# A graph transformer on one core: layer 2's first five groups read a second table, and the last chunk but one is packed before the last groups

## Chip, cores and metric

The kernel runs on one core of a Trainium2 chip as one program in one launch. The metric is the device time in microseconds (us) of one execution. Engines: TensorE (PE), VectorE (DVE), ScalarE (ACT), GpSimd (POOL), SyncE (SP), and the 16 DMA engines that move what SP and POOL order.

## What is computed

A normalised and rectified node matrix x (3125 x 128) goes through two layers of graph attention over 103,125 edges, the 3125 self loops among them. Cut to what matters:

```python
for l in range(2):
    xn = layernorm(x, ln1[l])
    xp = xn + (xn @ Wpos[l] + bpos[l] + deg[:, None] * Wdeg[l] + bdeg[l])
    q, k, v = (xp @ W + b for W, b in qkv[l])              # 8 heads of 16
    att = clip((q[dst] * k[src]).sum(head) / 4, -50, 50)
    alpha = softmax of att over the edges with the same dst
    x = x + segment_sum(v[src] * alpha, dst) @ Wo[l] + bo[l]
    x = x + gelu(layernorm(x, ln2[l]) @ W1[l] + b1[l]) @ W2[l] + b2[l]
return x_in + x
```

## The kernel before

Nodes stand in 25 blocks of 128, edges (sorted by destination) in 806 tiles of 128. Four tiles make a group: 202 groups a layer (`GROUPS`), of which the first six are seams with two one-hot matrices instead of one. The keys and values of a layer lie in a table in HBM, `kv_table[l]`, a row of 256 floats a node. A group goes through these steps:

- POOL gathers the k|v rows of each tile's sources with one indirect DMA a tile (L804), 128 rows of 1 KB, into `kvr`, a ring of eight groups. The ring's place comes free when DVE has made the messages of the group eight before.
- ACT builds the one-hot matrix of the destinations (`edge_spread`, L1282 and L1286), PE spreads q by it (`edge_q`, L1082) into bank 2, which has one buffer, so that a group's `edge_q` waits for the product of the group before.
- DVE multiplies k by q (L1678), sums by head, clips; ACT takes the exponential; DVE makes the messages (L1700); PE sums them by destination (`edge_sum`, L1095) and DVE adds the sum to `agg` (L1709).

Each layer is a loop over slots s, the same on every engine: in slot s stand group s and the dense steps that fall due. The 25 blocks are cut into nine chunks (seven of three blocks, two of two). When the edges of chunk c's nodes are done, at slot `BASE[c]`, its dense chain begins, one step in a given slot behind it: normalise (L1545), transpose (`turn`, L984), output projection (L1018), add to x (L1551), LayerNorm 2, feed-forward (L1026, Gelu on ACT L1241, L1039), LayerNorm 1, q|k|v of the next layer (L993; for the last chunk L1002 and L1007), `qkv_out` on DVE (L1570; last chunk L1581, L1585), and the store of the k|v half into `kv_table[l + 1]` by SP (L691). The last two chunks, 7 and 8, begin in slots 195 and 203, the last group is 201; so the last chunk's chain runs with no group beside it. For chunk 7 (`LATE`) tables `LATE_*` give other slots, counted from the last chunk's begin. POOL's first gather of layer 2 (`g == 0`) waits for the stores of the last two chunks. `rel_rows` (L637) loads the edge data that ACT makes one-hots of, on SP's queue; every load waits until the one-hots of two loads before are made.

Of the kernel before, what the change touches and what calls it, by code (L numbers as in the profile page):

```python
# [33 lines left out]
P = 128  # L34
# [7 lines left out]
G = 4  # L42
# [95 lines left out]
LATE_DVE = {DVE_LN2: -5, DVE_Y: 1, DVE_LN1: 5, DVE_QKV: 12, DVE_SCORES: 13, DVE_LOOP: 15}  # L138
LATE_PE = {PE_LN2: -4, PE_FF: -3, PE_FF + 1: -2, PE_Y: -1, PE_LN1: 5, PE_QKV: 9}
LATE_ACT = {ACT_STD2: -6, ACT_LN2: -4, ACT_FF: -3, ACT_FF + 1: -2, ACT_STD1: 2, ACT_LN1: 5, ACT_Q: 13, ACT_LOOP: 14}  # L140
LATE_SP = {SP_OUT: 6, SP_TABLE: 13}
# [4 lines left out]
def parts_at(s, late):  # L146

    for c in range(NCH) if s < GROUPS else reversed(range(NCH)):
        at = s - BASE[c]
        if c == LATE:  # L150
            moved = [part for part, slot in late.items() if BASE[-1] + slot == s]
            at = moved[0] if moved else -1 if at in late else at
        yield c, at
# [56 lines left out]
def turn_numbers():  # L210
# [28 lines left out]
    for phase in range(1, L + 1):  # L239
        for s in range(SLOTS):  # L240
            for c in range(NCH):
# [14 lines left out]
                if phase < L:  # L256
                    if at == PE_LN1:
                        use(phase, c, "ln1", a)
                    elif at == PE_QKV and c == NCH - 1:
                        use(phase, c, "p0", 5)  # L260
                        use(phase, c, "p1", 7)
                        use(phase, c, "pq", b)
                    elif at == PE_QKV:
                        use(phase, c, "p0", a)
                        use(phase, c, "p1", b)
                    elif at == PE_QKV + 1 and CHUNKS[c][1] == 3:
                        use(phase, c, "p2", a)
    return turns
# [5 lines left out]
def build(nc, x_in, src_flat, src_tiles, dst_tiles, dst_last, weights, out):  # L274
    with ExitStack() as ctx:
# [8 lines left out]
        kv_table = [nc.dram_tensor(f"kv_table{l}", [NP, KV], F32, kind="Internal").ap() for l in range(L)]  # L284
        rel_table = nc.dram_tensor("rel_table", [SC * P, P], BF16, kind="Internal").ap()
# [29 lines left out]
        loop_kv = sb("loop_kv", [P, 2, CB, KV])  # L315
        x_nat = sb("x_nat", [P, BLOCKS, D])
# [98 lines left out]

        s_x = [sem(f"s_x_in{k}") for k in range(X_LOADS)]
# [80 lines left out]
        s_table = [sem(f"s_table{u}") for u in range(2)]  # L497
        s_loop_att = sem("s_loop_att")
# [106 lines left out]
        def _(sp):  # L605
# [37 lines left out]
            rel_rows(1)  # L643

# [38 lines left out]

            def store_table(l, c):

                b0, nb = CHUNKS[c]
                blocks = read_perm(ENG.SP, b0, nb)
                table = kv_table[l].rearrange("(b p) c -> p b c", p=P)
                for j, b in enumerate(blocks):
                    sp.wait_ge(*read(l, c, f"p{j}"))  # L690
                    sp.dma_start(table[:, bass.ds(b, 1), :], qkv[:, buffer(l, c), j:j + 1, D:3 * D]).then_inc(s_table[buffer(l, c)], 16)  # L691
# [12 lines left out]
            for l in range(L):  # L704
                for s in range(SLOTS):
# [3 lines left out]
                    if (l, s) == (0, 2 * BODY):  # L709
                        load_x0()  # L710
                    for c, at in parts_at(s, LATE_SP):
# [9 lines left out]
        def _(pool):  # L721
# [70 lines left out]
            for n in range(L * GROUPS):  # L792
# [3 lines left out]
                elif g == 0:  # L796
                    for u in range(2):
                        c = NCH - 1 - u
                        pool.wait_ge(s_table[buffer(l, c)], stored(l, c))
                if n >= RING:  # L800
                    pool.wait_ge(s_msg, n - RING + 1)
                for j in range(gathers(n)):
                    step = row_of(n, at_begin=True) + j
                    pool.indirect_dma_start(kvr[:, n % RING, j, :], None, kv_table[l], bass.IndirectOffsetOnAxis(ap=srcidx[:, step:step + 1], axis=0)).then_inc(s_kv[n % RING], 16)  # L804

        @program.tensor
        def _(pe):
# [235 lines left out]
            def dense_parts(phase, s):  # L1043

                for c, at in parts_at(s, LATE_PE):
# [39 lines left out]

            def edge_sum(n):
# [13 lines left out]
            for l in range(L):  # L1100
                if l:
                    pe.wait_ge(s_q, l * NCH)
# [13 lines left out]
        def _(act):  # L1116
# [126 lines left out]
            def dense_parts(phase, s):  # L1243

                for c, at in parts_at(s, LATE_ACT):
# [41 lines left out]

            def edge_exp(n):
# [7 lines left out]

            edge_spread(0)
# [3 lines left out]
            for l in range(L):  # L1301
                for s in range(SLOTS):
                    n = l * GROUPS + s
                    if s < GROUPS:
                        edge_exp(n)
                        if s + 2 < GROUPS:
                            edge_spread(n + 2)
                    dense_parts(l + 1, s)
                    if l + 1 < L and s - BASE[-1] in ACT_NEXT:
# [3 lines left out]
        def _(dve):  # L1313
# [62 lines left out]
            def place_steps():  # L1376
# [8 lines left out]
                dve.wait_ge(s_const, CONSTS)  # L1385

# [172 lines left out]
            def qkv_out(phase, c, j):  # L1559
# [3 lines left out]
                if j == 0:  # L1563
# [3 lines left out]
                    if c >= 2:  # L1567
                        dve.wait_ge(s_table[buffer(phase, c)], stored(phase, c - 2))
                r = CHUNKS[c][0] + j
                dve.scalar_tensor_tensor(out=qkv[:, buffer(phase, c), j, :], in0=u_deg[:, phase, :], scalar=deg[:, 1, r:r + 1], in1=bank[k][:, 0:3 * D], op0=ALU.mult, op1=ALU.add).then_inc(s_read[k], 1)  # L1570

            def qkv_out_last(phase, c):
# [4 lines left out]
                dve.wait_ge(s_table[buffer(phase, c)], stored(phase, c - 2))  # L1577
                for j in range(nb):
# [48 lines left out]
            def dense_parts(phase, s):  # L1627

                for c, at in parts_at(s, LATE_DVE):
# [42 lines left out]

            def edge_prod(n):

                dve.wait_ge(s_kv[n % RING], landed(n))
                dve.wait_ge(s_qe, n + 1)
# [34 lines left out]
            def edge_iteration(n):  # L1711
# [12 lines left out]
                add(1)  # L1724
                edge_att(n)
# [103 lines left out]
```

## Time and profile before

| | |
|---|---|
| runs of the kernel | 2794.82, 2804.16, 2808.82 us; median 2804.16 |
| the profiled execution | 2801.51 us, span 2799.8 us |
| busy share of the span | PE 61%, DVE 61%, POOL 56%, ACT 34% |
| mean granted TensorE clock | 0.673 of full speed |

No engine is busy for more than 61% of the span, so the time lies in waits between them; the chain of waits and the timelines tell which. A timeline row gives the start, the duration, engine, line and operation, and in brackets how long the engine stood idle before it and what released it. "remote" is what the profile writes where it found no releaser on this core. Between the layers POOL has no gathers for 56.41 us, the only long pause of its kind.

### The profile page before, as it was taken

The page shows a single profiled execution, that of the slowest core. Times are in us where ns is not written, and L with a number is a line of the kernel's source. Part 1 is how long each engine was busy: PE and PEld are TensorE (multiplying, and loading weights), DVE is VectorE, ACT ScalarE, POOL GpSimd, SP SyncE. Part 2 cuts the span into 40 slices and gives each one's busy share as a digit, 9 for nine tenths or more (in the row PEclk, how much of TensorE's full clock was granted, in tenths as well). Part 3 has the DMA queues.
Part 4 walks back from the last instruction along what each step waited for, and adds up shares of the span by engine and source line. Part 5 has one row for each costly group of instructions (what it writes and reads, how often), then busy time and mean ns, then how long its engine had stood idle before and what let it go on. Part 6 is the DMA issues. An engine that isn't in the chain of part 4 may idle for free.

```text
span 2799.8 us, 32409 instructions
## 1 busy us (share of the span) xinstructions
PE 1706.9 (61%) x8227; PEld 1479.7 (53%) x8227; DVE 1711.9 (61%) x5103; ACT 941.3 (34%) x2179; POOL 1568.4 (56%) x1669
## 2 busy tenths in 40 slices
PE   5655656566565666665773556666566666556666
PEld 4345545555455555554653555555555555555555
DVE  9355666666566656656673556565566556565656
ACT  7122233242424243232442223323242324223244
POOL 5436655556555655556516656655656565555651
PEclk8776576676767676566676656656675667666577
DMA  2434333333333333333313333333333333333330
GB/s 68 135 108 137 115 116 110 110 116 107 97 113 96 107 105 109 95 105 109 106 44 111 105 105 106 112 105 99 110 107 109 94 110 103 108 99 107 106 108 23
DMA packets 123504, 289.29 MB, mean 103 GB/s; under 512 B 31524, under 2 KB 57056, under 8 KB 123328
## 3 DMA queue, kind: packets, MB, share of 16 engines
q0 software_dynamic: 77824, 212.31, 25.9%
q1 hardware_dynamic: 45504, 74.92, 8.0%
q8 instruction: 76, 1.25, 0.2%
q14 instruction: 100, 0.82, 0.1%
HBM read 275.44 MB, written 8.38 MB: 101 GB/s over the span
## 4 chain that ended last, share of the span: by engine, by line
another core or an unknown queue 30%; DVE 29%; PE 17%; issue 17%; ACT 5%; DVEq 2%; DMA 0%; SPq 0%; POOL 0%; ACTq 0%
DVE agg L1709 11%; PE bank L1082 8%; PE bank L1095 5%; DVE prod L1678 3%; DVE onehot L1670 3%; DVE kvr L1325 2%; ACT onehotT L1286 2%; ACT apart L1282 2%; DVEq L594 2%; DVE attc L1694 1%; DVE msg L1700 1%; DVE att L1683 1%; DVE attnan L1688 1%; PE bank L1039 1%
## 5 line engine op out<-in xcount | busy, mean ns | idle before, releaser
L804 POOL DMA_INDIRECT kvr<-kv_table,srcidx x1612 | 1526.8, 947 | 1141.5 <-DVE msg L1700 605.7
L1082 PE MATMUL bank<-q,onehotT 128*128 x3320 | 714.0, 384 | 677.3 <-ACT onehotT L1286 280.6
L1082 PEld LDWEIGHTS bank<-q,onehotT 128*128 128x128 f32 x3320 | 622.8, 280 | 786.5 <-issue 782.8
L1095 PE MATMUL bank<-msg,onehot 128*128 128x136 f32 x3320 | 739.8, 393 | 350.7 <-DVE msg L1700 317.2
L1095 PEld LDWEIGHTS bank<-msg,onehot 128*128 128x128 f32 x3320 | 670.3, 290 | 389.4 <-DVE msg L1700 353.0
L1709 DVE TENSOR_TENSOR agg<-agg,bank 128x136 f32 x1624 | 470.0, 289 | 652.1 <-remote 603.2
L1292 ACT ACTIVATE bank<-attc 128x32 f32<-128x32 f32 x404 | 81.2, 201 | 1648.5 <-DVE attc L1694 1335.7
L1678 DVE TENSOR_TENSOR prod<-kvr,bank 128x512 f32<-128x512 f32 x404 | 275.0, 681 | 172.7 <-remote 97.2
L1282 ACT ACTIVATE apart<-relT,minus_p 128x512 bf16<-128x512 bf16 x416 | 293.8, 706 | 3.2 <-DMA relT<-rel_table 2.8
L1670 DVE TENSOR_TENSOR onehot<-bank,rel 128x512 f32<-128x512 f32 x416 | 282.5, 682 | 0.2
L1700 DVE TENSOR_TENSOR msg<-kvr,bank 128x512 f32<-128x512 f32 x404 | 273.8, 678 | 2.8 <-ACT bank L1292 2.8
L1683 DVE TENSOR_REDUCE att<-prod 128x32 f32<-128x512 f32 x404 | 272.9, 676 | 0.1
L1286 ACT ACTIVATE onehotT<-apart 128x512 f32<-128x512 bf16 x416 | 261.8, 629 | 13.1
L1551 DVE TENSOR_TENSOR x<-x,bank 128x384 f32<-128x384 f32 (+1 forms) x36 | 18.9, 524 | 142.6 <-remote 60.2
L1689 DVE TENSOR_SCALAR attc<-att 128x32 f32<-128x32 f32 x404 | 94.0, 233 | 0.0
L1295 ACT ACTIVATE msg<-attc 128x32 f32<-128x32 f32 x404 | 86.0, 213 | 0.0
L1039 PE MATMUL bank<-w,hT 128*128 128x128 f32 x400 | 74.7, 340 | 8.9 <-issue 8.9
L1694 DVE COPY_PREDICATED attc<-attnan,zeros 128x32 f32<-128x32 uint8 x404 | 75.0, 186 | 0.0
L1688 DVE TENSOR_TENSOR attnan<-att 128x32 uint8<-128x32 f32 x404 | 74.0, 183 | 0.1
L1039 PEld LDWEIGHTS bank<-w,hT 128*128 128x128 f32 x400 | 63.0, 237 | 16.4 <-issue 12.6
L1292 ACT ACT_TABLE_LOAD x51 | 65.4, 1283 | 0.9
L1026 PE MATMUL bank<-xnT,w 128*128 128x384 f32 (+1 forms) x144 | 59.8, 549 | 0.7 <-ACT xnT L1219 0.7
(217 smaller groups left out, 888.8 us busy)
## 6 DMA issues: line engine op xcount, KB each, us to landing
relT<-rel_table SPq DMA_DIRECT2D x104, 512.0 KB
kvr<-kv_table,srcidx POOLq DMA_INDIRECT x1612
loop_kv<-kv_table SPq DMA_DIRECT2D x25, 128.0 KB
kv_table<-qkv SPq DMA_DIRECT2D x25, 128.0 KB
kv_table<-onehot SPq DMA_DIRECT2D x8, 256.0 KB, 2.2
w<-weights SPq DMA_DIRECT2D x2, 840.0 KB, 7.4
loops<-x_in SPq DMA_DIRECT2D x5, 320.0 KB, 5.4
q<-qkv SPq DMA_DIRECT2D x25, 64.0 KB
```

The source lines that it names most:

```text
L804: pool.indirect_dma_start(kvr[:, n % RING, j, :], None, kv_table[l], bass.IndirectOffsetOnAxis(ap=srcidx[:, step:step + 1], axis=0)).then_ ...
L1039: mm = pe.matmul(o, hT[:, f, j * P:(j + 1) * P], w[l][:, W_2 + f * D:W_2 + (f + 1) * D], start=False, stop=f == FC - 1)
L1082: mm = pe.matmul(bank[2][:, j * D:(j + 1) * D], onehotT[:, m % OHT, j, :], q[:, bass.ds(ranks[j + h], 1), :].rearrange("p a c -> p (a c)") ...
L1095: mm = pe.matmul(sum_ps(n, k), onehot[:, m % OH, j, :], msg[:, n % 2, j, :], start=(m, j) == of[0], stop=(m, j) == of[-1])
L1282: act.activation(apart[:], relT[:, m // BODY % 2, r, :], ACT.Abs, bias=minus_p[:]).then_inc(s_apart, 1)
L1286: act.activation(onehotT[:, m % OHT, :, :].rearrange("p j e -> p (j e)"), apart[:], ACT.Relu, bias=1.0, scale=-1.0).then_inc(s_ohT, 1)
L1292: act.activation(ex[:, 0:t * H], attc[:, n % 2, 0:t * H], ACT.Exp).then_inc(s_ex, 1)
L1670: dve.tensor_tensor(onehot[:, m % OH, :, :], iota_ps.unsqueeze(1).broadcast_to([P, G, P]), rel[:, row:row + G].unsqueeze(2).broadcast_to([ ...
L1678: dve.tensor_tensor(prod[:, 0:t, :], kvr[:, n % RING, 0:t, 0:D], bank[2][:, 0:t * D].rearrange("p (j c) -> p j c", c=D), ALU.mult).then_in ...
L1683: dve.tensor_reduce(att[:, n % 2, 0:t * H], prod[:, 0:t, :].rearrange("p j (h d) -> p (j h) d", d=HD), AX, ALU.add).then_inc(s_att, 1)
L1700: dve.tensor_tensor(by_head(msg[:, n % 2, 0:t, 0:D]), by_head(kvr[:, n % RING, 0:t, D:KV]), ex[:, 0:t * H].rearrange("p (j h) -> p j h", h ...
L1709: dve.tensor_tensor(target, target, sum_ps(n, j), ALU.add).then_inc(s_agg, 1)
```

## The change

A second table, `early_table`, gets the same rows as layer 2's table for the chunks 0 to 7, and zeros for the two blocks of the last chunk. The first five groups of layer 2 are gathered from it, without waiting for the last chunk. What their edges lack, the rows of the last chunk, PE makes from `qkv` in SBUF by one-hot products (`edge_patch`: for each tile two matmuls of 256 columns) and DVE adds to `kvr` (`add_patch`). The ten one-hot matrices for it are built by ACT in layer 1 (`patch_onehot`), from source numbers that SP loads. From group 5 on layer 2 reads `kv_table[1]` as before. Chunk 7's dense chain is packed into slots 195 to 200, in both layers; a step may now stand at the slot's beginning, middle or end (PRE, MID, POST).

```diff
-LATE_DVE = {DVE_LN2: -5, DVE_Y: 1, DVE_LN1: 5, DVE_QKV: 12, DVE_SCORES: 13, DVE_LOOP: 15}
-LATE_PE = {PE_LN2: -4, PE_FF: -3, PE_FF + 1: -2, PE_Y: -1, PE_LN1: 5, PE_QKV: 9}
...
-LATE_SP = {SP_OUT: 6, SP_TABLE: 13}
+LATE_DVE = {DVE_NORM: (-8, POST), DVE_O: (-7, MID), DVE_LN2: (-7, POST), DVE_Y: (-4, MID), DVE_LN1: (-4, POST), DVE_QKV: (-3, MID),
+            DVE_SCORES: (13, POST), DVE_LOOP: (15, POST)}
+LATE_PE = {PE_OUT: (-8, POST), PE_O: (-7, PRE), PE_LN2: (-7, POST), PE_FF: (-6, PRE), PE_FF + 1: (-6, POST), PE_Y: (-5, POST),
+           PE_LN1: (-4, POST), PE_QKV: (-3, PRE)}
...
+LATE_SP = {SP_OUT: (-3, POST), SP_TABLE: (-3, POST)}
+EARLY = 5
...
                 for j, b in enumerate(blocks):
                     sp.wait_ge(*read(l, c, f"p{j}"))
+                    if c < NCH - 1:
+                        sp.dma_start(early[:, bass.ds(b, 1), :], qkv[:, buffer(l, c), j:j + 1, D:3 * D]).then_inc(s_early[buffer(l, c)], 16)
...
                 elif g == 0:
+                    pool.wait_ge(s_zeroed, 16 * len(LAST_BLOCKS))
+                    for c in (NCH - 3, NCH - 2):
+                        pool.wait_ge(s_early[buffer(l, c)], stored(l, c))
+                elif l and g == EARLY:
                     for u in range(2):
                         c = NCH - 1 - u
                         pool.wait_ge(s_table[buffer(l, c)], stored(l, c))
+                table = early_table if l and g < EARLY else kv_table[l]
...
+            def edge_patch(n):
+                l, g = step_of(n)
+                c = NCH - 1
+                for k in range(len(LAST_BLOCKS)):
+                    pe.wait_ge(*read(l, c, f"p{k}"))
+                pe.wait_ge(s_hot, (g + 1) * len(LAST_BLOCKS))
+                for half in range(2):
+                    claim(l, g, f"patch{half}")
+                    for j in range(2 * half, 2 * half + 2):
+                        o = use(l, g, f"patch{half}")[:, j % 2 * KV:(j % 2 + 1) * KV]
+                        for k, b in enumerate(LAST_BLOCKS):
+                            rows = min(P, N - b * P)
+                            mm = pe.matmul(o, hot[g * len(LAST_BLOCKS) + k][0:rows, j * P:(j + 1) * P], qkv[0:rows, buffer(l, c), k, D:3 * D], start=k == 0, stop=k == len(LAST_BLOCKS) - 1)
+                    mm.then_inc(full(l, g, f"patch{half}")[0], 1)
...
+                    edge_patch(l * GROUPS)
                     pe.wait_ge(s_q, l * NCH)
...
+                    dense_parts(l + 1, s, PRE)
                     if s + 1 < GROUPS:
                         edge_q(n + 1)
+                    if l and s + 1 < EARLY:
+                        edge_patch(n + 1)
                     if 1 <= s <= GROUPS:
                         edge_sum(n - 1)
                     dense_parts(l + 1, s)
...
+                act.activation(patch_apart[:], srcT, ACT.Abs, bias=patch_bias[:, k:k + 1]).then_inc(s_patch_apart, 1)
+                act.wait_ge(s_patch_apart, m + 1)
+                act.activation(hot[m], patch_apart[:], ACT.Relu, bias=1.0, scale=-1.0).then_inc(s_hot, 1)
...
+            def add_patch(n):
+                l, g = step_of(n)
+                for half in range(2):
+                    dve.wait_ge(*full(l, g, f"patch{half}"))
+                    target = kvr[:, n % RING, 2 * half:2 * half + 2, :]
+                    dve.tensor_tensor(target, target, bank[TURN[l, g, f"patch{half}"][0]][:].rearrange("p (j c) -> p j c", c=KV), ALU.add).then_inc(read(l, g, f"patch{half}")[0], 1)
...
                 dve.wait_ge(s_kv[n % RING], landed(n))
+                if n >= GROUPS and n % GROUPS < EARLY:
+                    add_patch(n)
                 dve.wait_ge(s_qe, n + 1)
```

PE, from the sums of layer 1's last groups on, before. L1095 is an edge sum, L1026 and L1039 are chunk 7's feed-forward, the L984 at the end is the last chunk's transposition:

```order
L1095 MATMUL bank<-msg,onehot 128x136 x4
L1026 MATMUL bank<-xnT,w 128x256 x2
L1095 MATMUL bank<-msg,onehot 128x136 x4
L1026 MATMUL bank<-xnT,w 128x256 x2
L1095 MATMUL bank<-msg,onehot 128x136 x2
L819 MATMUL bank<-bias,ones 128x128
L1039 MATMUL bank<-w,hT 128x128 x4
L819 MATMUL bank<-bias,ones 128x128
L1039 MATMUL bank<-w,hT 128x128 x4
L984 MATMUL bank<-ident,xn 128x128 x2
```

The same engine and place in the changed kernel. L1176 is the edge sum, L1147 edge_q, L1058 chunk 7's q|k|v, L1049 a transposition, the last one that of the last chunk:

```order
L1176 MATMUL bank<-msg,onehot 128x136 x4
L1049 MATMUL bank<-ident,xn 128x128 x2
L884 MATMUL bank<-bias,ones 128x384
L1058 MATMUL bank<-w,xnT 128x384
L884 MATMUL bank<-bias,ones 128x384
L1058 MATMUL bank<-w,xnT 128x384
L632 TENSOR_LOAD rankrow
L1147 ISA
L1147 MATMUL bank<-q,onehotT 128x128
L1147 ISA
L1147 MATMUL bank<-q,onehotT 128x128
L1176 MATMUL bank<-msg,onehot 128x136 x10
L1049 MATMUL bank<-ident,xn 128x128 x2
```

Chunk 7's products, which stood between the last edge sums and behind them, now stand before the last group's edge_q, its q|k|v among them; before, that q|k|v (L993) stood in the last chunk's chain.

PE again, in the changed kernel, from the last chunk's last product (L1072) to group 1's patch:

```order
L884 MATMUL bank<-bias,ones 128x128
L1072 MATMUL bank<-w,xnT 128x128
L1164 MATMUL bank<-qkv,patch 128x256 x8
L625 TENSOR_LOAD blockrank
L1147 ISA
L1147 MATMUL bank<-q,onehotT 128x128
L1147 ISA
L1147 MATMUL bank<-q,onehotT 128x128 x2
```

The eight products of the patch (L1164) are new and stand ahead of group 0's edge_q, and later behind those of groups 1 to 4.

SP, the stores of chunk 7 into layer 2's table, before:

```order
L637 DMA relT<-rel_table 128x2x1024 x2
L599 TENSOR_LOAD permrow
L691 ISA
L691 DMA kv_table1<-qkv 128x256
L691 ISA
L691 DMA kv_table1<-qkv 128x256
```

and in the changed kernel:

```order
L675 DMA relT<-rel_table 128x2x1024 x2
L637 TENSOR_LOAD permrow
L746 ISA
L746 DMA early_table<-qkv 128x256
L747 DMA kv_table1<-qkv 128x256
L746 ISA
L746 DMA early_table<-qkv 128x256
L747 DMA kv_table1<-qkv 128x256
```

The store into the new table stands ahead of the other, and both behind the load of layer 2's first edge data (relT), as the store did before.

## Rows read from the trace of the kernel before

**Rows 1.** The page: the chain that ended last, by engine
```profile
another core or an unknown queue 30%; DVE 29%; PE 17%; issue 17%; ACT 5%; DVEq 2%; DMA 0%; SPq 0%; POOL 0%; ACTq 0%
```

**Rows 2.** The page: costliest groups; busy, mean ns, idle before, releaser
```profile
L1709 DVE TENSOR_TENSOR agg<-agg,bank 128x136 f32 x1624 | 470.0, 289 | 652.1 <-remote 603.2
...
L1282 ACT ACTIVATE apart<-relT,minus_p 128x512 bf16<-128x512 bf16 x416 | 293.8, 706 | 3.2 <-DMA relT<-rel_table 2.8
...
L1286 ACT ACTIVATE onehotT<-apart 128x512 f32<-128x512 bf16 x416 | 261.8, 629 | 13.1
```

**Rows 3.** Timelines of POOL, PE and DVE: start us, us; 219 to 232
```profile
219.83 0.94 POOL L804 DMA_INDIRECT kvr<-kv_table,srcidx  x1 [3.10 <-DVE msg L1700]
...
228.58 0.95 POOL L804 DMA_INDIRECT kvr<-kv_table,srcidx  x1 [0.30 <-issue]
...
225.37 1.83 PE L1095 MATMUL bank<-msg,onehot 128*128 128x136 f32 x8
...
231.38 0.30 DVE L1709 TENSOR_TENSOR agg<-agg,bank 128x136 f32 x1 [5.01 <-remote]
```

**Rows 4.** Timeline of POOL, layer 2's first and 36th gather
```profile
1472.60 0.94 POOL L804 DMA_INDIRECT kvr<-kv_table,srcidx  x1 [56.41 <-DMA kv_table<-qkv]
...
1516.53 0.95 POOL L804 DMA_INDIRECT kvr<-kv_table,srcidx  x1 [0.30 <-issue]
```

**Rows 5.** Timeline of PE, layer 2's edge_q of groups 1 and 2, later ones
```profile
1480.27 3.77 PE L1082 MATMUL bank<-q,onehotT 128*128 x16 [1.82 <-DVE prod L1678]
1489.07 3.78 PE L1082 MATMUL bank<-q,onehotT 128*128 x16 [5.02 <-DVE prod L1678]
...
1530.66 2.05 PE L1082 MATMUL bank<-q,onehotT 128*128 x16 [1.83 <-ACT onehotT L1286]
1532.54 2.02 PE L1095 MATMUL bank<-msg,onehot 128*128 128x136 f32 x16
```

**Rows 6.** Timeline of DVE, layer 2's products of groups 0, 1, 2 and 5
```profile
1479.33 0.69 DVE L1678 TENSOR_TENSOR prod<-kvr,bank 128x512 f32<-128x512 f32 x1 [3.96 <-DMA kvr<-kv_table,srcidx]
...
1488.13 0.69 DVE L1678 TENSOR_TENSOR prod<-kvr,bank 128x512 f32<-128x512 f32 x1 [5.78 <-remote]
...
1521.79 0.69 DVE L1678 TENSOR_TENSOR prod<-kvr,bank 128x512 f32<-128x512 f32 x1 [30.16 <-remote]
...
1540.36 0.69 DVE L1678 TENSOR_TENSOR prod<-kvr,bank 128x512 f32<-128x512 f32 x1 [0.23 <-PE bank L1082]
```

**Rows 7.** Timelines of POOL and DVE, the end of layer 1's first run
```profile
141.17 0.95 POOL L804 DMA_INDIRECT kvr<-kv_table,srcidx  x1 [0.30 <-issue]
...
141.65 1.12 DVE L1745 SCALAR_TENSOR_TENSOR qkv<-u_deg,deg,bank 128x128 f32<-128x128 f32 x4 [27.17 <-remote]
```

**Rows 8.** Timeline of DVE: group 201's product, the last chunk's chain
```profile
1443.94 0.42 DVE L1678 TENSOR_TENSOR prod<-kvr,bank 128x256 f32<-128x256 f32 x1 [0.15 <-issue]
...
1452.23 0.42 DVE L1545 TENSOR_TENSOR xn<-agg,rsum 128x256 f32<-128x256 f32 x1
...
1464.89 0.42 DVE L1551 TENSOR_TENSOR x<-x,bank 128x256 f32<-128x256 f32 x1 [4.42 <-PE bank L1039]
...
1470.01 0.48 DVE L1581 SCALAR_TENSOR_TENSOR qkv<-u_deg,deg,bank 128x256 f32<-128x256 f32 x1 [0.26 <-PE bank L1002]
```

**Rows 9.** Timeline of PE, products with 256 columns of chunks 7 and 8
```profile
1446.25 1.03 PE L1026 MATMUL bank<-xnT,w 128*128 128x256 f32 x4
...
1458.51 3.78 PE L1026 MATMUL bank<-xnT,w 128*128 128x256 f32 x8
```

**Rows 10.** Timelines of DVE and PE, the last chunk in layer 2
```profile
2781.18 0.42 DVE L1545 TENSOR_TENSOR xn<-agg,rsum 128x256 f32<-128x256 f32 x1
...
2783.51 0.38 PE L984 MATMUL bank<-ident,xn 128*128 128x128 f32 x2
```

**Rows 11.** Windows: PE, PEld, DVE, ACT, POOL busy, PEclk, DMA share, GB/s
```profile
1476.00:1492.00 16.00, 9.15 (x42) 8.57 (x42) 6.41 (x15) 4.82 (x12) 12.04 (x14) 0.50 0.43 133
...
1528.00:1536.00 8.00, 4.73 (x40) 4.33 (x38) 3.97 (x13) 5.25 (x10) 4.72 (x5) 1.00 0.33 96
```

More of the change, by code:

```diff
@@ L267, in turn_numbers @@
                         use(phase, c, "p2", a)
+        if phase < L:
+            for g in range(EARLY):
+                use(phase, g, "patch0", 1)
+                use(phase, g, "patch1", 3)
     return turns
@@ L315, in build @@
         loop_kv = sb("loop_kv", [P, 2, CB, KV])
+        patch = sb("patch", [P, 5, G * P])
+        patch_apart = sb("patch_apart", [P, G * P], BF16)
+        patch_bias = sb("patch_bias", [P, len(LAST_BLOCKS)])
         x_nat = sb("x_nat", [P, BLOCKS, D])
@@ L414, in build @@
         q_nat = qkv[:].rearrange("p u b c -> p u (b c)")[:, :, 0:G * D].rearrange("p u (b c) -> p u b c", c=D)
+        srcT = patch[:, 4, :]
+        spare = (loop_kv[:].rearrange("p u b c -> p (u b c)"), loops[:].rearrange("p b c -> p (b c)"))
+        hot = [patch[:, k, :] for k in range(4)] + [t[:, k * G * P:(k + 1) * G * P] for t in spare for k in range(3)]
         s_x = [sem(f"s_x_in{k}") for k in range(X_LOADS)]
@@ L497, in build @@
         s_table = [sem(f"s_table{u}") for u in range(2)]
+        s_early = [sem(f"s_early{u}") for u in range(2)]
+        s_zeroed = sem("s_zeroed")
+        s_src_table = sem("s_src_table")
+        s_srcT = sem("s_srcT")
+        s_patch_bias = sem("s_patch_bias")
+        s_patch_apart = sem("s_patch_apart")
+        s_hot = sem("s_hot")
         s_loop_att = sem("s_loop_att")
@@ L710, in _ @@
                         load_x0()
+                        zero_last()
+                    for g in range(EARLY):
+                        if l == 0 and s - patch_slot(g) == SP_PATCH:
+                            load_sources(g)
                     for c, at in parts_at(s, LATE_SP):
@@ L1041, in ff_out, with dense_parts @@
                     mm.then_inc(full(phase, c, "y")[0], 1)
-            def dense_parts(phase, s):
-                for c, at in parts_at(s, LATE_PE):
+            def dense_parts(phase, s, where=POST):
+                for c, at in parts_at(s, LATE_PE, where):
                     nb = CHUNKS[c][1]
@@ L1308, in _ @@
                     dense_parts(l + 1, s)
+                    for g in range(EARLY):
+                        if l == 0 and s - patch_slot(g) in ACT_PATCH:
+                            patch_onehot(g, ACT_PATCH.index(s - patch_slot(g)))
                     if l + 1 < L and s - BASE[-1] in ACT_NEXT:
@@ L1577, in qkv_out_last @@
                 dve.wait_ge(s_table[buffer(phase, c)], stored(phase, c - 2))
+                dve.wait_ge(s_early[buffer(phase, c)], stored(phase, c - 2))
                 for j in range(nb):
@@ L1671, in edge_onehot @@
                                       rel[:, row:row + G].unsqueeze(2).broadcast_to([P, G, P]), ALU.is_equal).then_inc(s_oh, 1)
+            def add_patch(n):
[4 more added lines that the diff above has]
+                    dve.tensor_tensor(target, target, bank[TURN[l, g, f"patch{half}"][0]][:].rearrange("p (j c) -> p j c", c=KV), ALU.add).then_inc(read(l, g, f"patch{half}")[0], 1)
+                for half in range(2):
+                    dve.wait_ge(*read(l, g, f"patch{half}"))
             def edge_prod(n):
                 dve.wait_ge(s_kv[n % RING], landed(n))
+                if n >= GROUPS and n % GROUPS < EARLY:
+                    add_patch(n)
                 dve.wait_ge(s_qe, n + 1)
```

59 lines of the change are left out of this document (48 added, 11 removed).

## Prediction

> **What bounds the kernel now.** I read the page's chain of waits first. Its largest share, 30%, is "another core or an unknown queue", ahead of DVE at 29% [rows 1]; on one core that name can only mean that the profile found no releaser. The costliest groups say where it falls: DVE's agg addition L1709 waited 652.1 us, 603.2 of it for "remote" [rows 2]. L1709 waits for one thing only, TensorE's edge sum, so the releaser is TensorE although its row had ended.
>
> The timelines show when this happens. In the 200s GpSimd issues eight gathers without a break, from 219.83 to 229.53; an edge sum ends at 227.20, 7.4 us into that run, yet DVE starts on it at 231.38, 1.9 us after the run's end [rows 3]. At the start of layer 2 there is a run of 36 gathers, 1472.60 to 1517.48 [rows 4]. The product for group 0 comes 6.7 us into it, after a wait for its gather; that for group 1 at 1488.13, 4.1 us after its edge_q ended (1484.04); that for group 2 at 1521.79, 28.9 us after its edge_q ended (1492.85) and 4.3 us after the run's end [rows 5, 6]. In layer 1's first run, whose last gather starts at 141.17, DVE waits 27.17 us for "remote" and goes on at 141.65, 0.5 us before the run ends [rows 7]. I take this as a mechanism of this kernel: a TensorE result that ends more than about 7 us into an unbroken run of gathers mostly becomes visible only near the run's end: here -0.5, +1.9 and +4.3 us from it, mean +1.9. What ends earlier, or between runs, comes on time.
>
> So between the layers there are two costs. First the last chunk's chain: normalised at 1452.65, its qkv complete at 1470.49, 17.8 us [rows 8], then 2.1 us until the first gather of layer 2 at 1472.60. Then the held results: group 5's product comes only at 1540.36 [rows 6].
>
> **The change part by part.** The place is the layer boundary; the sum goes to the product of group 5, the first that uses the real table in both kernels.
>
> 1. Packing of the last chunk but one. Its second feed-forward product, LayerNorm and qkv now lie in the last six groups before group 201, instead of behind the edges. For the last chunk the same steps from the end of the feed-forward to qkv take 1464.89 to 1470.49, 5.6 us, with little beside them [rows 8]. Hidden wholly they cost 0; with the whole feed-forward unhidden, from 1458.51 [rows 9], 12.0. I take 5.6, the nearest row: these groups have no gathers beside them and run close to TensorE's and DVE's own work, so there is little cover. The last chunk is then normalised at 1458.3, not 1452.65. Nothing is gained behind it: its chain did not wait for these steps.
>
> 2. Earlier gathers. GpSimd now waits for the chunk before. Its qkv falls about where group 201's product is now, 1443.94 [rows 8], plus 5.6: 1449.5. Its store stands in SP's queue behind the relT load, which itself waits for layer 1's last one-hot. With the 2.1 us of a store, and zero to 6 us for that load, GpSimd starts between 1451 and 1458, say 1453, instead of 1472.60.
>
> 3. What that run meets. Twenty gathers at 1.25 us [rows 4] last 24.7 us, to about 1477.7. The last chunk's chain has its TensorE steps from 1458.4 on, so from 5 us into the run. By the mechanism the first step that ends beyond 7 us is held until 1.9 us after the run, 26.6 us from its start: 19.6 us are lost. A somewhat later start moves the hold to a later step but hardly its length. The chain ends at 1458.3 + 17.8 + 19.6 = 1495.7 instead of 1470.49. This is the step on which the forecast rests; its other end is 0 (first rival).
>
> 4. The groups behind it. Twelve gathers (groups 5 to 7) follow from 1495.7 + 2.1 = 1497.8 in a run of 14.7 us, to 1512.5; results are held from 1504.8 to 1514.4. Products with 256 columns as in the patch take 0.26 us a record at the upper clock (1.03 for four, two records a product) and 0.47 at the lower (3.78 for eight) [rows 9]. So eight of them take 4.1 to 7.6 us and edge_q of a group with two one-hots 2.05 to 3.77 [rows 5]. Patch and edge_q of group 0 end at 1502 to 1507: on time for the earlier half, held for the later. DVE's two additions of 128x512, priced by the product of that shape, are 2 x 0.69 = 1.4 us [rows 6]. If group 0 is on time, group 1 is the held one, at about 1516; if group 0 is held, group 0 comes at 1516 and group 1 at 1524. From there a patched group costs TensorE 2.05 + 4.1 + 2.02 (edge sum) = 8.2 us [rows 5], more than DVE's addition adds to its own 5 to 6 us; bank 2 has one buffer, so nothing overlaps the next edge_q. Three such intervals and one of today's, (1540.36 - 1521.79)/3 = 6.2, put group 5 at 1546.7 to 1554.7, against 1540.36: +6.3 to +14.3, +10.3 in the middle.
>
> 5. Layer 2's end. The last chunk's normalised rows are ready at 2781.60 but TensorE's transposition starts at 2783.51, behind the other chunk's products [rows 10]: 1.9 us go when those are moved forward. If the packing costs its 5.6 us there too, this is +3.7. I take -1.9, since most of that chunk's steps already stood in these groups.
>
> 6. Layer 1. Ten more one-hots on ACT take 0.71 + 0.63 us each as the existing ones do [rows 2], 13.4 us in all, in a layer where ACT stands seldom on the path (5% of the chain [rows 1]); the 23 further stores of 128 KB stand beside 806 gathers of the same size a layer, 3%. I cost both at 0, with 13.4 as the end if ACT had no cover.
>
> Sum: +10.3 - 1.9 = +8.4 on the profiled execution's 2801.5: 2809.9. The median of the runs is 2.7 above that execution, so it could as well read 2812; I record 2810. About 0.5%, 14 us, is what a measurement of this kernel can tell from no change.
>
> **The rivals.**
>
> A, the gathers do run beside the chain (faster). Then step 3 costs nothing: the chain ends at 1476.1, patch and edge_q of group 0 take to about 1484.8, its product is at 1486.2 with the additions; four patched intervals (32.7) and 6.2 put group 5 at 1525.1, -15.3, with step 5 -17.2: 2784. For it: results do come on time sometimes in a run, as group 0's, and group 1's was held only 4.1 us. Against it: in all three runs of rows 3, 4 and 7 the later ones were held to about the end, and the new run lies right over seven TensorE steps of the chain. The Trainium skill (SBUF — State Buffer, "Who interferes with whom") has it that a DMA never contends with a compute engine. By that rule the early gathers would be free and the time would be rival A's; the 28.9 us of group 2 speak against applying it to the issue of gathers by GpSimd, and the trace does not show by what path TensorE's results are held. 0.28.
>
> B, TensorE's clock stays low through the patched groups (slower). At the lower clock a patched group takes 3.77 + 7.6 + 3.7 (2.02 scaled by 3.77/2.05) = 15.1 us, 6.9 more than in step 4; over four groups +27.6: 2837, and 2824 if half of them run so. It decides from about two groups on. For it: between 1476 and 1492 the granted clock was 0.50 with TensorE busy for 9.15 of 16 us; against it: between 1528 and 1536 it was 1.00 with 4.73 of 8, about the same share, and eight further products a group only add to it [rows 11]. The Trainium skill (TensorE: Matmul & The Clock Gate, "What's actually happening") says that the low clock is the idle state and that activity lifts it. By that alone B would fall away and the sum would stay at 2810; the two windows of rows 11, at one share and two clocks, are why I keep it. 0.20.
>
> C, the gathers start no earlier, because the store waits behind the relT load until the last chunk is nearly done. Then one run of 20 and more follows the chain as now, its results are held as now, the patch is on top: the saving of step 3's hold and the later groups about cancel, and I put it at 2810 too, 2800 to 2820. 0.10: the load's wait ends with layer 1's last one-hot, which stands two groups before the end.
>
> **How the numbers follow.** Forecast 0.42, A 0.28, B 0.20, C 0.10. The forecast's own range, from steps 1, 4 and 5, is 2798 to 2822. Faster by over 0.5%: A, 0.28. Slower: B and the upper edge of the forecast and C, 0.20 + 0.06 = 0.26. Within: 0.46. The range over the cases goes from a little below A, since the packing may hide (5.6 us) in it, to B with nearly all of its groups: 2778 to 2834.
>
> **What would show it.** In the changed kernel's trace: GpSimd's first gather of layer 2 near 1453 (step 2; C if beyond 1465); a stretch in the last chunk's chain where DVE or ACT waits close to 20 us for a TensorE step whose row has ended, ending with the run of twenty (step 3; A if no wait there exceeds 5 us); qkv complete near 1496 (A: 1476); patched groups 8 us apart (B: 15, at clock 0.50); group 5's product near 1550; in layer 2 the last transposition right behind the normalised rows (step 5). The forecast is wrong if the first gather is early and the chain does not stand still, or if the groups behind it are far from 8 us.

## The result and the profile after

The changed kernel takes 2808.68 us (median of 42 runs, 2798.09 to 2818.50) against 2802.65 us of the kernel before (42 runs beside them, 2793.85 to 2808.82): ratio 1.0023, 95% interval 1.0016 to 1.0030. It is slower by about 6 us, a quarter of a per cent, inside the half per cent that was forecast as no change. The profiled execution took 2807.47 us with a span of 2805.7.

The timeline of POOL at the layer boundary shows the first and last early gather, the first from the real table, and the next after a pause (columns as in [rows 4]):

```profile
1457.80 0.94 POOL L869 DMA_INDIRECT kvr<-early_table,srcidx  x1 [37.38 <-DMA early_table<-qkv]
...
1481.53 0.95 POOL L869 DMA_INDIRECT kvr<-early_table,srcidx  x1 [0.30 <-issue]
1495.12 1.05 POOL L869 DMA_INDIRECT kvr<-kv_table,srcidx  x1 [12.64 <-DMA kv_table<-qkv]
...
1509.32 0.94 POOL L869 DMA_INDIRECT kvr<-kv_table,srcidx  x1 [0.30 <-issue]
1516.85 0.94 POOL L869 DMA_INDIRECT kvr<-kv_table,srcidx  x1 [6.58 <-DVE msg L1820]
```

POOL begins 14.8 us earlier than before [rows 4], and does twenty gathers in one run (a series without a break) beside the last chunk's chain. The same chain on PE and DVE:

```profile
1469.03 3.78 PE L1091 MATMUL bank<-xnT,w 128*128 128x256 f32 x8 [0.66 <-issue]
...
1475.17 1.16 PE L1104 MATMUL bank<-w,hT 128*128 128x128 f32 x8
1488.45 0.69 PE L1049 MATMUL bank<-ident,xn 128*128 128x128 f32 x2 [12.12 <-DVE xn L1638]
...
1494.16 9.11 PE L1164 MATMUL bank<-qkv,patch 128*128 128x256 f32 x16
```

```profile
1461.83 0.42 DVE L1652 TENSOR_TENSOR xn<-agg,rsum 128x256 f32<-128x256 f32 x1
1465.23 0.42 DVE L1658 TENSOR_TENSOR x<-x,bank 128x256 f32<-128x256 f32 x1 [2.98 <-PE bank L1083]
...
1486.00 0.42 DVE L1658 TENSOR_TENSOR x<-x,bank 128x256 f32<-128x256 f32 x1 [15.85 <-remote]
1491.15 0.48 DVE L1690 SCALAR_TENSOR_TENSOR qkv<-u_deg,deg,bank 128x256 f32<-128x256 f32 x1 [2.76 <-PE bank L1067]
1492.53 0.48 DVE L1690 SCALAR_TENSOR_TENSOR qkv<-u_deg,deg,bank 128x256 f32<-128x256 f32 x1 [0.90 <-PE bank L1067]
```

The reader is to see one place: the second feed-forward product (L1104) ends on PE at 1476.33, 18.5 us into the run of early gathers. DVE begins with it at 1486.00, 9.7 us later and 3.5 us after the run's end (1482.48), and the wait carries the name "remote". The chain's earlier products, up to 15.0 us into the run (L1091, 1472.81), came at once, as ACT's timeline shows for the last of them:

```profile
1472.85 0.47 ACT L1326 ACTIVATE hT<-bank,w 128x256 f32<-128x256 f32 x1 [0.38 <-issue]
```

From the normalised rows to qkv the chain takes 30.8 us (1462.25 to 1493.01) against 17.8 before [rows 8].

DVE's products of groups 0 to 5 of layer 2, and PE's clock while groups 2 to 4 are patched (windows, columns as in [rows 11]):

```profile
1506.67 0.69 DVE L1798 TENSOR_TENSOR prod<-kvr,bank 128x512 f32<-128x512 f32 x1 [2.67 <-issue]
...
1515.29 0.69 DVE L1798 TENSOR_TENSOR prod<-kvr,bank 128x512 f32<-128x512 f32 x1
...
1525.50 0.69 DVE L1798 TENSOR_TENSOR prod<-kvr,bank 128x512 f32<-128x512 f32 x1
...
1534.16 0.69 DVE L1798 TENSOR_TENSOR prod<-kvr,bank 128x512 f32<-128x512 f32 x1
...
1542.82 0.69 DVE L1798 TENSOR_TENSOR prod<-kvr,bank 128x512 f32<-128x512 f32 x1
...
1547.59 0.68 DVE L1798 TENSOR_TENSOR prod<-kvr,bank 128x512 f32<-128x512 f32 x1
```

```profile
1519.00:1545.00 26.00, 26.00 (x143) 18.04 (x143) 14.83 (x35) 8.65 (x18) 9.49 (x11) 0.99 0.31 93
```

Groups 2, 3 and 4, all patched, are 8.66 us apart, group 2 comes 10.2 after group 1, and group 5, the first without a patch, 4.77 after group 4. PE is busy for the whole window at a clock of 0.99.

To compare kernels the distance between two products is taken: group 194 of layer 1 (no packed step yet), group 201 (the layer's last), and group 5 of layer 2, called 207 here. The times are starts of that group's product on DVE in each trace.

| us | before | change | packing alone | run behind | early 3 | pause | early 2 | change again |
|---|---|---|---|---|---|---|---|---|
| 194 to 201 | 31.7 | 38.1 | 39.0 | 38.2 | 38.3 | 39.3 | 39.1 | 39.2 |
| the last chunk, normalised to qkv | 17.8 | 30.8 | 19.3 | 21.1 | 19.3 | 19.4 | 19.3 | 29.9 |
| 201 to 207 | 96.4 | 93.0 | 97.6 | 116.5 | 88.0 | 93.0 | 88.9 | 94.2 |
| 194 to 207 | 128.1 | 131.1 | 136.6 | 154.7 | 126.3 | 132.4 | 128.1 | 133.3 |

The experiments ran in sessions in which the kernel before took 2829 to 2841 us, so only ratios, and distances within a trace, are compared with the first two columns. Distances run longer there too: three kernels of those sessions that carry no packing (the paced ones and the slowly filled ring, below) take 33.2 to 33.4 us from group 194 to 201, where before took 31.7, and 17.0 to 18.3 for the chain.

### The profile page after: what moved, and what is told of

Read it like the earlier page. It is cut to its first block, busy times and chain, and to the rows that moved or that the text cites. A ratio compares the mean times of both kernels' runs of the same rounds, so it can differ in the third digit from the quotient of the medians.

```text
span 2805.7 us, 32692 instructions
## 1 busy us (share of the span) xinstructions
PE 1704.6 (61%) x8307; PEld 1458.7 (52%) x8307; DVE 1719.0 (61%) x5114; ACT 954.1 (34%) x2199; POOL 1569.8 (56%) x1669
## 4 chain that ended last, share of the span: by engine, by line
another core or an unknown queue 29%; DVE 29%; PE 18%; issue 16%; ACT 4%; DVEq 2%; DMA 0%; SPq 0%; ACTq 0%
DVE agg L1829 11%; PE bank L1147 8%; PE bank L1176 5%; DVE prod L1798 3%; DVE onehot L1779 3%; ACT onehotT L1371 2%; DVE kvr L1431 2%; ACT apart L1367 2%; DVEq L632 2%; DVE attc L1814 1%; DVE msg L1820 1%; PE bank L1164 1%; DVE att L1803 1%; DVE attnan L1808 1%
## 5 line engine op out<-in xcount | busy, mean ns | idle before, releaser
L869 POOL DMA_INDIRECT kvr<-kv_table,srcidx x1592 | 1508.4, 948 | 1103.3 <-DVE msg L1820 623.3
L1147 PE MATMUL bank<-q,onehotT 128*128 x3320 | 686.5, 372 | 655.5 <-ACT onehotT L1371 271.2
L1147 PEld LDWEIGHTS bank<-q,onehotT 128*128 128x128 f32 x3320 | 599.2, 271 | 768.2 <-issue 765.7
L1176 PE MATMUL bank<-msg,onehot 128*128 128x136 f32 x3320 | 725.8, 387 | 356.9 <-DVE msg L1820 331.6
L1176 PEld LDWEIGHTS bank<-msg,onehot 128*128 128x128 f32 x3320 | 657.0, 285 | 394.2 <-DVE msg L1820 365.0
L1104 PE MATMUL bank<-w,hT 128*128 128x128 f32 x400 | 71.2, 327 | 8.7 <-issue 8.5
L1104 PEld LDWEIGHTS bank<-w,hT 128*128 128x128 f32 x400 | 60.1, 226 | 14.3 <-issue 10.3
L1091 PE MATMUL bank<-xnT,w 128*128 128x384 f32 (+1 forms) x144 | 61.8, 564 | 5.3 <-ACT hT L1326 2.7
```

The source lines that it names most:

```text
L869: pool.indirect_dma_start(kvr[:, n % RING, j, :], None, table, bass.IndirectOffsetOnAxis(ap=srcidx[:, step:step + 1], axis=0)).then_inc(s_ ...
L1104: mm = pe.matmul(o, hT[:, f, j * P:(j + 1) * P], w[l][:, W_2 + f * D:W_2 + (f + 1) * D], start=False, stop=f == FC - 1)
L1147: mm = pe.matmul(bank[2][:, j * D:(j + 1) * D], onehotT[:, m % OHT, j, :], q[:, bass.ds(ranks[j + h], 1), :].rearrange("p a c -> p (a c)") ...
L1176: mm = pe.matmul(sum_ps(n, k), onehot[:, m % OH, j, :], msg[:, n % 2, j, :], start=(m, j) == of[0], stop=(m, j) == of[-1])
```

## The experiments

**Packing alone.** The kernel before with only the packed tables and the PRE, MID, POST positions (the lines are against the change).

```diff
-EARLY = 5
+EARLY = 0
 ...
-                    pool.wait_ge(s_zeroed, 16 * len(LAST_BLOCKS))
-                    for c in (NCH - 3, NCH - 2):
-                        pool.wait_ge(s_early[buffer(l, c)], stored(l, c))
 ...
-                    edge_patch(l * GROUPS)
```

> The kernel before with chunk 7's chain packed into slots 195 to 200 as in the change, and nothing else of it: no second table, no early gathers, no patch, no extra one-hots. Theory (packing costs about 6 us ahead of the last chunk and nothing gives them back between the layers; layer 2's end gains 2): group 201's product comes about 6 us later against group 194's than before (before 31.7 us between them, now about 38), the last chunk's chain stays near 18 us, the time is 3 to 6 us above before, ratio 1.001 to 1.002. Rival (the packing is hidden, and the change loses its gain by the work it adds in layer 1 and by the patched groups): 31 to 33 us between the two products and a time of 0 to 2 us below before.

Ratio 1.0034 (1.0015 to 1.0053). Groups 194 to 201 take 39.0 us, the chain 19.3. The theory's sign holds: packing alone costs 7.3 us ahead of the last chunk against the trace of before, 5.7 against the unpacked kernels of the later sessions, and nothing returns between the layers. The ratio is above the 1.001 to 1.002 that was expected, with an interval that reaches into it.

**Early run behind the chain.** The change with the last chunk's stores waited for first.

```diff
                     for c in (NCH - 3, NCH - 2):
                         pool.wait_ge(s_early[buffer(l, c)], stored(l, c))
+                    for u in range(2):
+                        c = NCH - 1 - u
+                        pool.wait_ge(s_table[buffer(l, c)], stored(l, c))
```

> The change, but GpSimd's first gather from the second table waits for the last chunk's stores too, so that no gather runs beside the last chunk's chain. Theory (gathers hold TensorE's results): the chain from its normalised rows to qkv takes 18 to 21 us instead of the change's 30.8, no wait in it for a finished TensorE step exceeds 3 us; then 32 gathers run without a break and hold groups 0 and 1, group 5 comes some 15 us later than in the change and the time is near 2822. Rival (the chain of the change is long for another reason, as the slots packed before it or the low clock): the chain keeps 28 to 31 us here too, and the time is near 2835, since 25 us of gathers are no longer beside it.

Ratio 1.0071 (1.0051 to 1.0091). The chain takes 21.1 us, so its 30.8 in the change are the gathers' doing: the second feed-forward product is taken on at once. The hold has moved behind. Timelines of POOL and of DVE in this kernel, the end of the 32 gathers and group 1's addition:

```profile
1495.55 0.94 POOL L872 DMA_INDIRECT kvr<-early_table,srcidx  x1 [65.72 <-DMA kv_table<-qkv]
...
1534.46 0.95 POOL L872 DMA_INDIRECT kvr<-kv_table,srcidx  x1 [0.30 <-issue]
```

```profile
1507.76 0.69 DVE L1801 TENSOR_TENSOR prod<-kvr,bank 128x512 f32<-128x512 f32 x1 [4.02 <-PE bank L1150]
...
1540.80 1.28 DVE L1790 TENSOR_TENSOR kvr<-kvr,bank 128x512 f32<-128x512 f32 x2 [30.01 <-remote]
```

DVE waits 30.01 us for group 1's addition, which starts 5.4 us after the run's end at 1535.41; the product that it needs ended on PE at 1514.51, so 26.3 us of the wait are the hold. Group 5 comes 23.6 us later than in the change, against 15 expected.

**Three early groups.** `EARLY = 3`, nothing else.

> The change with three early groups instead of five: 12 early gathers instead of 20, six one-hots, three patches. Theory: the run of 12 ends about 15 us after its start, so that the last chunk's second feed-forward product, which the change held for 9.6 us, becomes visible within 3 us of its end; the chain takes 20 to 23 us instead of 30.8; then 20 gathers run from the last store on and hold group 1 to their end. Group 5's product comes 8 to 12 us earlier than in the change, time near 2798. Rival (no hold, the chain is long for another reason): chain 28 to 31 us, and two patches less give 2 x 4 us: near 2800.

Ratio 1.0010 (0.9996 to 1.0025). The chain takes 19.3 us with no wait for a finished product over 0.1 us, although the first of its feed-forward products ended 13.0 us into the run of 12. Groups 194 to 207 take 126.3 us, 4.8 and 7.0 less than in the two traces of the change, where 8 to 12 were expected: the hold returns behind the chain, in the run of 20 from 1498.89 to 1524.03, where group 1's product comes 18 us after group 0's. The second feed-forward product here, on DVE's timeline, with nothing held:

```profile
1490.85 0.42 DVE L1658 TENSOR_TENSOR x<-x,bank 128x256 f32<-128x256 f32 x1 [5.46 <-PE bank L1104]
```

**The run broken once.**

```diff
+                elif l and g == 3:
+                    pool.wait_ge(*read(l, NCH - 1, "y"))
                 table = early_table if l and g < EARLY else kv_table[l]
```

> The change with its run of 20 early gathers broken once: before group 3's GpSimd waits until DVE has read the last chunk's second feed-forward product. Theory (an unbroken run holds TensorE's results): that product becomes visible within 3 us of its end instead of 9.6, the chain takes 20 to 23 us instead of 30.8, the remaining gathers (8 and then 12) follow in one run, so that groups 0 and 1 are held as in the change; time 5 to 10 us below the change, 2799 to 2804. Rival (what holds is not the run, or the chain is long for another reason): the chain keeps 28 to 31 us and the time is that of the change, 2808, or more.

Ratio 1.0023 (1.0011 to 1.0036), no gain. The pause does what it should in the chain, 19.4 us instead of 30.8: with POOL at rest when the product ends, it is taken on at once. So the gathers beside it are what holds it. But the rest of the gathers then follow in one run from 1490.16 to 1514.93, and DVE's additions and product of group 0 stand still in its place:

```profile
1501.56 0.69 DVE L1789 TENSOR_TENSOR kvr<-kvr,bank 128x512 f32<-128x512 f32 x1 [0.19 <-issue]
1514.89 0.69 DVE L1789 TENSOR_TENSOR kvr<-kvr,bank 128x512 f32<-128x512 f32 x1 [12.64 <-remote]
1518.63 0.69 DVE L1800 TENSOR_TENSOR prod<-kvr,bank 128x512 f32<-128x512 f32 x1 [3.05 <-remote]
```

Group 0's edge_q ended on PE at 1509.73, its product starts 8.9 us later. So most of the 11.4 us that the chain gained are lost here, and group 5 comes as long after group 201 as in the change (93.0).

**Two early groups.** `EARLY = 2`.

> The change with two early groups: 8 early gathers, two patches. Theory: the early run is over 10 us after its start, before the last chunk's feed-forward; its chain takes 20 us as with three early groups; a run of 24 gathers follows from the last store and holds group 1 or 2 longer than three early groups did, one patched group less saves 4 us: from group 194's product to layer 2's group 5 between 124 and 130 us (before 128.1, the change 131.1, three early groups 126.3); ratio 1.000 to 1.002. Rival (fewer early gathers lose what they brought): as packing alone, 134 us or more, ratio 1.003.

Ratio 1.0004 (0.9989 to 1.0019), 128.1 us from 194 to 207: as expected, level with before. In the run of 24 behind the chain DVE waits 19.2 us for group 1's addition, 15.1 of them after the patch's first half, which it needs, had ended on PE.

**The kernel before, paced.** Its run of 36 is cut.

```diff
                     pool.wait_ge(s_msg, n - RING + 1)
+                if l in (1,) and 2 <= g <= RING:
+                    pool.wait_ge(s_prod, n - 1)
```

> The kernel before, but in layer 2 GpSimd gathers group 2 to 8 only when DVE has begun the product two groups earlier, so that the first run is 8 to 12 gathers long instead of 36. Theory (a long unbroken run holds TensorE's results): no product of groups 1 to 5 waits 10 us or more for a finished edge_q (before: 28.9 for group 2); group 5's product comes 40 to 50 us after the layer's first gather instead of 67.8. Part of that is lost again, since the gathers made in the long run let groups 3 to 11 go faster before: over the layer 5 to 12 us remain, ratio 0.996 to 0.998. Rival (TensorE's results are late whenever GpSimd gathers, whatever the run's length): group 5 still comes 60 us or more after the first gather, ratio 1.000 to 1.004.

Ratio 0.9995 (0.9981 to 1.0009). Group 5's product comes 43.0 us after the layer's first gather (1493.72 to 1536.72), before 67.8, and no product of groups 1 to 5 waits over 6.8 us; the rival's mechanism falls. The time stays, since the ring is filled later. DVE after the paced stretch:

```profile
1536.72 0.68 DVE L1680 TENSOR_TENSOR prod<-kvr,bank 128x512 f32<-128x512 f32 x1
...
1560.85 0.69 DVE L1680 TENSOR_TENSOR prod<-kvr,bank 128x512 f32<-128x512 f32 x1 [5.07 <-remote]
1575.71 0.29 DVE L1711 TENSOR_TENSOR agg<-agg,bank 128x136 f32 x1 [14.17 <-remote]
1591.83 0.69 DVE L1680 TENSOR_TENSOR prod<-kvr,bank 128x512 f32<-128x512 f32 x1 [13.07 <-remote]
```

POOL issues 32 gathers without a break from 1546.52 to 1586.22, and DVE waits 14.17 and 13.07 us for two results that ended in it. From group 194 to layer 2's group 11 this kernel needs 167.0 us, the one before 162.9: the 24 us are gone six groups later.

**Both layers paced.** The same with `l in (0, 1)`.

> As the kernel before with paced groups 2 to 8 in both layers. In layer 1 the first run is then 8 gathers instead of 32, while TensorE still prepares the layer. Theory: DVE's wait of 27.2 us for a TensorE result near 114 to 142 us falls below 10, the first product comes 15 to 30 us earlier than at 159 us, and group 20's by 10 to 25; with layer 2's part the ratio is 0.988 to 0.995. Rival (the wait in layer 1's first run is not the run's): the first product stays within 5 us of where it was, and the ratio is that of the pacing in layer 2 alone.

Ratio 1.0014 (0.9996 to 1.0031). In layer 1 the wait of 27.17 us [rows 7] is gone (5.24 in its place) and the first product comes at 131.64 instead of 159.08. Group 20's comes at 288.2, before 281.4, and 285.0 in the kernel of the same session that is paced in layer 2 alone: a run of 28 gathers from 169.54 to 204.23, with waits of 9.94 and 16.92 us for results that ended in it, took it back. The first half of the expectation held, the second, and the ratio, did not.

**Two early groups, paced.** Both edits together.

> The change with two early groups, and in both layers groups 2 to 8 gathered only when the product two groups earlier has begun. Theory: no run beside the chain or behind it holds a result for 10 us; from group 194's product to layer 2's group 5 under 120 us, and layer 1 begins as in the paced kernel before: ratio 0.986 to 0.994, below the paced kernel before by the early groups' part of up to 5 us or level with it. Rival: packing and patches cost more than the early gathers bring once the runs are short too: 5 to 10 us above the paced kernel before.

Ratio 1.0054 (1.0041 to 1.0067), 117.8 us from 194 to 207 against 106.2 for the kernel before paced in both layers, whose median of the same session is 11.5 us lower. The rival's direction holds, and the price is above its 5 to 10 us: with the begin paced, packing and patch cost more than early gathers bring. The theory's distance under 120 us held, its ratio did not, and a run of 28 gathers from 1555.3 on still held results.

**The ring filled slowly.**

```diff
+                ahead = min(RING - 1, 2 + max(0, g - RING) // 4)
+                if g >= ahead:
+                    pool.wait_ge(s_prod, n - ahead + 1)
```

> The kernel before, with GpSimd held two products ahead in each layer for groups 2 to 8, and then one group more for every four groups until the ring's seven (group 28), so that the ring is filled again without a long run. Theory (the paced kernel's gain of 24 us up to group 5 was lost in the run of 28 to 32 gathers that filled the ring again): no run beyond 16 gathers in the first 40 groups of a layer; both gains stay, 10 to 25 us in each layer, ratio 0.983 to 0.993. Rival (what the held results cost is only shifted, since gathers and results cannot both go on at more than about one group in 6.4 us): group 40 of layer 2 comes where it came before against the last group of layer 1, ratio 0.998 to 1.002.

Ratio 1.0030 (1.0012 to 1.0048): neither; runs stay at 16 gathers or less, group 11 of layer 2 is 12 us earlier against group 194 (150.9 us), and at its group 20 it is 6.7 us late (224.0 against 217.3). At group 40 it stands where the kernel paced in layer 2 stands (353.7 and 353.9, before 345.5): the gain is gone, as the rival has it.

**Three, and two products ahead throughout.** The same wait with `ahead = 3` and `ahead = 2` in all groups.

> The kernel before, with GpSimd never more than three products ahead in either layer. Theory: the runs are 4 to 8 gathers everywhere; the layers begin as in the paced kernels and lose nothing later; between the begins the interval of groups stays at 6.3 to 6.5 us: ratio 0.980 to 0.993. Rival (short runs cost GpSimd's pauses, and seven groups ahead are needed): 6.6 to 7.0 us a group, ratio 1.02 to 1.08.

> As the one with three products ahead, with two. Theory: one run holds one group's gathers at most times, results are seldom held, but a group's gather must land between two products: 6.3 to 6.8 us a group, ratio 0.985 to 1.03. Rival: 7 us a group as in the paced stretch (35.1 us for five groups), ratio 1.06 to 1.09.

Ratios 1.0555 (1.0524 to 1.0587) and 1.0519 (1.0477 to 1.0562): between groups 20 and 194 of layer 1 a group takes 7.00 us in both, before 6.50 (6.59 with the ring filled slowly, in the same session). With three ahead the rival held; with two the interval is the rival's, the ratio below its 1.06. The runs did not become short: 86 and 78 of them are of twelve gathers, before 9. So these two kernels show what a short look-ahead costs, and not what short runs would bring.

**The change again**, unaltered.

> The change once more, unaltered, for a second trace of it. Theory: the last chunk's chain again stands still for 8 to 12 us at a TensorE result that ends over 15 us into the run of 20 early gathers and becomes visible 1 to 4 us after that run; group 194's product to group 201's takes 37 to 39 us (packing), group 194's to layer 2's group 5 130 to 133 us; ratio 1.001 to 1.004. Rival (the held step of the first trace was a single event, and the change lies level with fewer early groups without it): no step of the chain held beyond 3 us and 120 to 124 us between those two products.

Ratio 1.0033 (1.0017 to 1.0048). The same step is held again:

```profile
1478.36 0.48 DVE L1652 TENSOR_TENSOR xn<-agg,rsum 128x256 f32<-128x256 f32 x1
1481.56 0.42 DVE L1658 TENSOR_TENSOR x<-x,bank 128x256 f32<-128x256 f32 x1 [2.73 <-PE bank L1083]
1501.72 0.42 DVE L1658 TENSOR_TENSOR x<-x,bank 128x256 f32<-128x256 f32 x1 [15.25 <-remote]
```

The product ended at 1491.86, 18.5 us into the run, and was taken on 9.9 us later, 3.6 us after the run's end at 1498.11. It was no single event. The two distances, 39.2 and 133.3 us, lie 0.2 and 0.3 above the ranges expected.

No version beat the kernel before clearly; the nearest, pacing in layer 2 and two early groups, are level with it, and so, by their intervals, are three early groups and pacing in both layers.

## Why the prediction was right, step by step

The time (2810 forecast, 2808.7 measured) came out nearer than the terms deserve, by luck: the hold was taken 9.9 us too large, and against it layer 1 and the packing ended 4.0 us later and the chain's other products took 3.3 us longer than the sum had it.

- Step 1, packing, 5.6 us: 6.4 measured (194 to 201, 31.7 to 38.1). Six further traces have 38.2 to 39.3, 6.5 to 7.6 above before, and about 5 to 6 above the 33.2 to 33.4 of the later sessions' unpacked kernels. Right, and packing alone is slower by its ratio.
- Step 2, first early gather near 1453: 1457.80. Of the 4.8 us 4.2 are layer 1's, which was later by that much at group 194 already. Right; rival C falls.
- Step 3, a hold of 19.6 us: the place, the name of the wait and its end after the run were right, the size was half. The prediction took 7 us into a run as the point from which results are held. That point fits the short runs between groups (last section) and was wrong here: the chain's results came at once up to 15.0 us, and one was held 9.7 us. The chain took 30.8 us instead of 37.4; of its 13.0 over before, 9.7 are the hold and the rest mostly products at a lower clock (from the second feed-forward product's addition to qkv 7.0 us against 5.6, at 0.50 between 1486 and 1494; the chain takes 19.3 to 21.1 where nothing is held). It was 6.6 us shorter than forecast and began 4.0 later, so its end, forecast for 1495.7, came at 1493.0.
- Step 4, 8.2 us a patched group: 8.66. A product of the patch takes 0.62 us (4.99 for eight) where 0.51 was assumed from the feed-forward's. Group 1 was forecast for 1516 as held to the end of the run of twelve; it came at 1515.29, but that is luck, since nothing that DVE waited for was held in that run: group 0's patch and edge_q, which ended 8.2 and 11.4 us into it, were taken on at once (1503.31 and 1506.67), the run ended at 1510.26, and group 1 waited for its own patch, done on PE at 1514.48. Group 5 was forecast for 1546.7 to 1554.7, it came at 1547.59. Rival B falls: the clock was 0.99 in the patched groups; only group 0's patch, 9.11 us, ran near the lower one.
- Step 5, -1.9 us at layer 2's end: the last chunk's transposition now starts 0.06 us after its rows are normalised (2788.80 to 2788.86, before 1.9), and the distance from the last product to the end fell from 26.1 to 23.8. But packing lengthened the last nine groups there from 49.0 to 50.9 us, so step 5 is about nothing.
- Step 6, layer 1 at 0: the profiled pair differs by 4.2 us at group 194, 2.6 of them ahead of the layer's first product (159.08 and 161.70). It is not the added work as far as the runs can tell: from the first product to group 194 packing alone, without that work, took 1268.4 us, and five kernels with it 1265.1 to 1272.8, mean 1269.5.

Laid end to end for the profiled pair: +4.2 ahead of group 194, +6.4 packing, -3.4 for what early gathers, hold and patch leave between 201 and 207, -1.3 behind: +5.9 of span. The expected large gain, 25 us of gathers taken out of the layer's begin, went to the packing, to the held step and to the patches. Against the same work with no early start (ratio 1.0071, where the change has 1.0023) about half of it is there, 13 to 14 us by the ratios; against the kernel before it is spent.

Rival A, gathers free beside the chain, falls: a chain near its 18 us (19.3 to 21.1) appears exactly where no run lies over the end of the second feed-forward product, in five of the seven kernels of the table that carry the packing, and not in the two traces of the change.

## What to carry to other kernels

Read a wait for "remote" against the runs of the engine that issues gathers: when a long series of them starts earlier, ask which TensorE result will end late in it, and count the wait to the series' end, not only the time saved. Filling a ring in one go holds results, whether at the layer's begin or six groups later; moving the fill moves the hold. And a chain packed ahead of a layer's last groups is not free: here it cost 5 to 6.4 us, about what the steps from the feed-forward's end to qkv take alone (5.6).

## What the runs showed of the hardware

By the semaphore events of the trace of before (a run ends at a break of over 0.7 us), TensorE results that ended 7 to 10 us into a run of gathers were visible more than 1 us late in 235 of 236 cases (mean 3.3 us late), 5 to 7 us into one in 62 of 152, and between runs in 28 of 169 (mean 1.7). Earlier in a run 46 of 320 were late; counted with breaks of over 2 us alone, none of 249 that ended within 5 us of a run's begin. None of the 1200 updates of ScalarE that can be paired with an instruction was late. So what ends between runs is mostly on time, and not always, as the prediction had it.

What is late is, as far as a trace tells, the signal and not the product. With three early groups, edge_q and the two halves of the patch of group 1 ended on PE at 1515.58, 1518.15 and 1520.66, and became visible at 1527.26, 1527.35 and 1527.45, 0.09 us apart.

Not expected: the last chunk's steps came at once up to 15 us into a run, in the change, and up to 13 with three early groups. In the runs of 20 to 36 gathers at layer 2's begin (nine traces) what ended up to 15.8 us in was at most 4.3 us late, and what ended from 15.9 us on 6 to 30 us. In layer 1's first run, before, a result that ended 8.3 us in was already 30.9 us late. What sets the point from which results are held was not found, nor by what path.

The Trainium skill (SBUF — State Buffer, "Who interferes with whom") says that a DMA never contends with a compute engine. That does not make these gathers free: the chain took 30 us beside twenty gathers and 19 to 21 where none ran beside the end of the same step. Whether GpSimd's issuing or the transfers that it starts delay what others see of TensorE, no run separates.
